# A graph gate with two unfolded chunks of twelve, its gathered sums copied by ScalarE, and its bias added to the query projection

### What is the reference?

```python
def _gate(h, q, Wg, bg, Wq, bq):
    B, L, F = q.shape
    N = h.shape[0] // B
    h3 = h.reshape(B, N, F)
    hg = jnp.einsum('bnf,gf->bng', h3, Wg[:, :F])
    qg = jnp.einsum('blf,gf->blg', q, Wg[:, F:]) + bg
    attn = jax.nn.sigmoid(hg[:, :, None, :] + qg[:, None, :, :])
    qi = jnp.einsum('bnlf,blf->bnf', attn, q)
    alpha = jax.nn.sigmoid(jnp.einsum('bnf,gf->bng', h3, Wq[:, :F]) + jnp.einsum('bnf,gf->bng', qi, Wq[:, F:]) + bq)
    hn = alpha * jnp.tanh(qi) + (1.0 - alpha) * h3
    return hn.reshape(B * N, F)
```

### What does the change do?

The sixth chunk of each graph is unfolded beside the twelfth, with the same split of its eight transposes. The copy of the gathered sums moves from VectorE to ScalarE. The bias `bg`, which the sigmoid added to every chunk, is added by VectorE to the query projection in PSUM, in three operations before the first layer; a row of 768 values is loaded to all partitions for it, into the space of `inv`, which is not yet in use.

```diff
-UNF = (CPB - 1,)
+UNF = (CPB // 2 - 1, CPB - 1)
 FOLDS = [k for k in range(CPB) if k not in UNF]
 NF = len(FOLDS)
...
             sp.dma_start(sel32[:], ins["sel"]).then_inc(S("ld_sel"), 16)
+            sp.dma_start(inv[:, :, :].rearrange("p r n -> p (r n)"), ins["bgrow"].partition_broadcast(P)).then_inc(S("ld_bg"), 16)
             sp.dma_start(bcol[:], ins["bcol"]).then_inc(S("ld_bcol"), 16)
...
             for j in range(3):
-                act.wait_ge(S("w_used"), QG + j + 1)
+                act.wait_ge(S("qg_sum"), j + 1)
                 act.copy(qgH[:, :, j * 256:(j + 1) * 256],
                          banks(2 * (j % 2), 2).rearrange("p (a b) -> p a b", b=256)).then_inc(S("qg_hi"), 1)
...
-                def sigmoids(c0, first_pair):
+                def sums(b, q, grp, par):
+
+                    act.wait_ge(S("qi_mm"), grp + 1)
+                    act.copy(th[:, 2 * q:2 * q + 2, bass.ds(b * NB, NB)], ps[:, 6 + par, 256:256 + 2 * NB]
+                             .rearrange("p (f n) -> p f n", n=NB)).then_inc(S("qi_ready"), 1)
+
+                def sigmoids(c0, b0, first_pair):
                     for k in range(2 * CPB):
-                        c, ft = c0 + k, k % CPB // 2
+                        c = c0 + k
                         act.wait_ge(S("z_ready"), c + 1)
                         z = banks(2 * (k % ZR), 2)
-                        act.activation(z, z, ACT.Sigmoid, bias=bcol[:, 12 + ft:13 + ft]).then_inc(S("sig_ready"), 1)
+                        act.activation(z, z, ACT.Sigmoid).then_inc(S("sig_ready"), 1)
                         j = k // GC - 2
                         if k % GC == 0 and (j >= 0 or not first_pair):
                             copy_sums(c0 + GC * (j + 1), j % 2)
+                        j = (k - 10) // GC
+                        if k % GC == 2 and (j >= 0 or not first_pair):
+                            sums(b0 + j // 3, j % 3, (b0 + g * B) * 3 + j, j % 2)
...
                 copy_sums(base + 8 * CPB - GC, 0)
+                sums(B - 1, 1, (g + 1) * B * 3 - 2, 0)
                 copy_sums(base + 8 * CPB, 1)
+                sums(B - 1, 2, (g + 1) * B * 3 - 1, 1)
...
+            bg = inv[:, :, :].rearrange("p r n -> p (r n)")
+            dve.wait_ge(S("ld_bg"), 16)
             for j in range(3):
-                dve.wait_ge(S("qg_hi"), j + 1)
                 q = banks(2 * (j % 2), 2).rearrange("p (a b) -> p a b", b=256)
                 cs = slice(j * 256, (j + 1) * 256)
+                dve.wait_ge(S("w_used"), QG + j + 1)
+                dve.tensor_tensor(q, q, bg[:, cs].unsqueeze(1).broadcast_to([P, QT, 256]), ALU.add).then_inc(S("qg_sum"), 1)
+                dve.wait_ge(S("qg_hi"), j + 1)
                 dve.tensor_tensor(qgL[:, :, cs], q, f(qgH[:, :, cs]), ALU.subtract).then_inc(S("qg_lo"), 1)
...
-                def sums(b, q, grp, par):
-
-                    dve.wait_ge(S("qi_mm"), grp + 1)
-                    dve.tensor_copy(th[:, 2 * q:2 * q + 2, bass.ds(b * NB, NB)], ps[:, 6 + par, 256:256 + 2 * NB]
-                                    .rearrange("p (f n) -> p f n", n=NB)).then_inc(S("qi_ready"), 1)
-
                 def graph_pair(c0, b0, first_pair):
                     for k in range(2 * CPB):
                         mul(c0 + k, k, b0 + k // CPB, not (first_pair and k < PR))
-                        j = (k - 9) // GC
-                        if k % GC == 1 and (j >= 0 or not first_pair):
-                            sums(b0 + j // 3, j % 3, (b0 + g * B) * 3 + j, j % 2)
```

More of the change, by code:

```diff
@@ L232, in build @@
         sems = {}
-        for name in """warm_ready ld_x ld_eye ld_const ld_sel ld_edge ld_q ld_bcol w_hi w_lo w_used chain achain pchain
+        for name in """warm_ready ld_x ld_eye ld_const ld_sel ld_edge ld_q ld_bcol ld_bg qg_sum w_hi w_lo w_used chain achain pchain
                 ln_var ln_std ln_h lnT lnH lnL edges_ready oh_ready src_ready oh_used counts_mm cr_ready cnt_ready
@@ L976, in sigmoids @@
                             copy_sums(c0 + GC * (j + 1), j % 2)
-                sigmoids(base, True)
+                        j = (k - 10) // GC
+                        if k % GC == 2 and (j >= 0 or not first_pair):
+                            sums(b0 + j // 3, j % 3, (b0 + g * B) * 3 + j, j % 2)
+                sigmoids(base, 0, True)
                 with act.Fori(1, B // 2) as bp:
-                    sigmoids(bp * (2 * CPB) + base, False)
+                    sigmoids(bp * (2 * CPB) + base, bp * 2, False)
                 copy_sums(base + 8 * CPB - GC, 0)
+                sums(B - 1, 1, (g + 1) * B * 3 - 2, 0)
                 copy_sums(base + 8 * CPB, 1)
+                sums(B - 1, 2, (g + 1) * B * 3 - 1, 1)
                 act.wait_ge(S("qi_ready"), 3 * B * (g + 1))
@@ L1464, in _ @@
                     graph_pair(bp * (2 * CPB) + base, bp * 2, False)
-                sums(B - 1, 1, (g + 1) * B * 3 - 2, 0)
-                sums(B - 1, 2, (g + 1) * B * 3 - 1, 1)
                 dve.wait_ge(S("qi_hi"), g + 1)
@@ L1881 @@
     bcol = np.zeros((P, 48 + NB), np.float32)
-    for c0, b in ((0, L0_gnn_b1), (6, L0_gnn_b2), (12, L0_gnn_bg), (18, L0_gnn_bq)):
+    for c0, b in ((0, L0_gnn_b1), (6, L0_gnn_b2), (18, L0_gnn_bq)):
         bcol[:, c0:c0 + KT] = a(b).reshape(KT, P).T
@@ L1897 @@
         "qT": a(L0_gnn_query_embs).reshape(B * LQ, KT, P).transpose(2, 1, 0),
-        "bcol": bcol,
+        "bcol": bcol, "bgrow": a(L0_gnn_bg),
         "weights": np.concatenate(stream),
```

### What did one profiled run look like?

How to read it: one execution, slowest core, us unless ns; L and a number is a source line. 1 busy time by engine, 2 the same in 40 slices (tenths; PEclk the granted TensorE clock), 3 DMA queues, 4 the chain that set the end, 5 groups by cost and what they waited for, 6 DMA issues and landing times.

```text
span 788.6 us, 13680 instructions
## 1 busy us (share of the span) xinstructions
PE 718.7 (91%) x5029; PEld 631.4 (80%) x5035; DVE 529.1 (67%) x850; ACT 444.7 (56%) x577; POOL 478.3 (61%) x268
## 2 busy tenths in 40 slices
PE   7999999879999999999899999997969999897997
PEld 3569999757777789999767777796959799697966
DVE  6971165579999953118399999836495667787363
ACT  3952442479999944432489999744343235364321
POOL 0003774579999967883599999967312348338720
PEclk9999999999999999999999999999888999999999
DMA  8031453333123114552431311145310445203201
GB/s 337 0 121 44 158 175 125 113 74 75 42 52 98 51 46 163 196 197 81 121 81 41 75 46 41 72 170 214 147 40 1 156 161 175 78 2 113 88 20 41
DMA packets 19636, 79.45 MB, mean 101 GB/s; under 512 B 3584, under 2 KB 4480, under 8 KB 19328
## 3 DMA queue, kind: packets, MB, share of 16 engines
q1 hardware_dynamic: 19008, 75.06, 29.2%
q10 hardware_dynamic: 576, 3.67, 1.2%
HBM read 65.35 MB, written 0.79 MB: 84 GB/s over the span
## 4 chain that ended last, share of the span: by engine, by line
PE 62%; DVE 23%; ACT 5%; issue 5%; POOL 3%; DMA 1%; DVEq 0%; POOLq 0%; SPq 0%; ACTq 0%
PE ps L291 12%; PE ps L293 11%; PE ps L292 11%; PE ps L553 9%; PE ps L570 7%; DVE prod L1445 5%; ACT ps L973 2%; PE ps L455 2%; PE ps L392 2%; POOL fold L1205 2%; DVE ru L1753 2%; PE ps L580 2%; DVE h2H L1299 1%; PE ps L456 1%; PE ps L532 1%
## 5 line engine op out<-in xcount | busy, mean ns | idle before, releaser
L1189 POOL TENSOR_TENSOR wL<-wraw,wH 128x1536 fp32r<-128x1536 f32 x67 | 238.8, 3567 | 227.8 <-ACT wH L871 196.7
L1205 POOL TENSOR_TENSOR fold<-prod 128x512 f32<-128x512 f32 x176 | 219.2, 1282 | 21.6 <-PE ps L570 14.3
L1445 DVE TENSOR_TENSOR prod<-ps,qT 128x1024 f32<-128x1024 f32 x192 | 223.6, 1218 | 12.7 <-PE ps L570 7.0
L973 ACT ACTIVATE ps<-ps,bcol 128x1024 f32<-128x1024 f32 x192 | 206.2, 1091 | 20.1 <-PE ps L553 19.5
L553 PE MATMUL ps<-sel,lhs 128*128 128x512 f32 x384 | 139.7, 447 | 18.3 <-DVE prod L1445 12.8
L871 ACT CAST wH<-wraw 128x1536 fp32r<-128x1536 f32 x70 | 103.3, 1478 | 51.4 <-PE ps L293 51.4
L291 PE MATMUL ps<-wH,hTH 128*128 128x256 f32 x384 | 109.9, 286 | 3.8 <-DVE hTL L1295 3.0
L570 PE MATMUL ps<-eye,fold 128*128 128x128 f32 x704 | 108.3, 277 | 2.5 <-POOL fold L1205 2.2
L292 PE MATMUL ps<-wL,hTH 128*128 128x256 f32 x384 | 109.5, 285 | 0.0
L293 PE MATMUL ps<-wH,hTL 128*128 128x256 f32 x384 | 109.5, 285 | 0.0
L570 PEld LDWEIGHTS ps<-eye,fold 128*128 128x128 f32 x704 | 88.5, 147 | 21.0 <-POOL fold L1205 2.1
(11 more groups left out here) (241 smaller groups left out, 1468.0 us busy)
## 6 DMA issues: line engine op xcount, KB each, us to landing
wraw<-in_weights SPq DMA_DIRECT2D x70, 768.0 KB, 4.3
lhs<-qgH SPq DMA_DIRECT2D x32, 96.0 KB, 2.8
lhs<-qgL SPq DMA_DIRECT2D x32, 96.0 KB, 2.4
lhs<-hgH SPq DMA_DIRECT2D x14, 192.0 KB, 2.7
lhs<-hgL SPq DMA_DIRECT2D x14, 192.0 KB, 3.1
arow<-in_att ACTq DMA_DIRECT2D x1, 2048.0 KB, 8.9
qT<-in_qT SPq DMA_DIRECT2D x1, 1536.0 KB, 8.6
arow<-in_att SPq DMA_DIRECT2D x2, 768.0 KB, 7.1
```

The lines of the kernel that those rows point to most:

```text
L973: act.activation(z, z, ACT.Sigmoid, bias=bcol[:, 12 + ft:13 + ft]).then_inc(S("sig_ready"), 1)
L1189: pool.tensor_tensor(wL[:, i % SPL, :], wraw[:, i % RAW, :], f(wH[:, i % SPL, :]), ALU.subtract)\
L1205: pool.tensor_tensor(fold[:, k % FR, :], src[:, 0:CH // 2], src[:, CH // 2:CH], ALU.add)\
L1445: dve.tensor_tensor(prod[:, k % PR, :].rearrange("p (l n) -> p l n", n=NB), banks(2 * (k % ZR), 2).rearrange("p (l n) -> p l n", n=NB), q. ...
```

### How long did it take before?

| | before |
|---|---|
| median of three runs | 788.48 us (784.87 to 790.5) |
| profiled execution, its own time | 790.42 us |
| its span | 788.6 us |
| granted TensorE clock, mean | 0.976 |
| TensorE busy | 718.7 us (91%) |
| VectorE busy | 529.1 us (67%) |
| GpSimd busy | 478.3 us (61%) |
| ScalarE busy | 444.7 us (56%) |
| 192 sigmoids of the gate, ScalarE | 206.2 us, 1091 ns each |
| 192 multiplies of the gate, VectorE | 223.6 us, 1218 ns each |
| 176 folds of the gate, GpSimd | 219.2 us, 1282 ns each |

### What was expected?

The prediction took VectorE to set the pace in the gate: 12 us lost to a second stall per graph minus 6 us gained from moved copies, about 6 us slower, so 793 us, between 784 and 799.

### Faster or slower?

New time over old: 1.0121, so slower.

The changed kernel takes 796.93 us (median, 796.73 to 800.54) against 787.17 us for the kernel before in the same comparison (784.87 to 790.5): 9.8 us slower, a ratio of 1.0121 (95% interval 1.0096 to 1.0146). The forecast was 793 us, range 784 to 799. The profiled execution took 797.02 us, span 795.1 us, with a mean granted TensorE clock of 0.977 (0.976 before).

A forecast was written before the change was run, and what follows sets the result against it.

The forecast's parts named there:

- VectorE sets the pace: In the gate: one graph takes VectorE 14.66 us: twelve multiplies at 1.14 us, three small copies, one stall of about 0.55 us.
- a buffer held by TensorE sets the stall: In the gate: the multiply four chunks after an unfolded one needs its buffer; about 0.55 us, about once per graph.
- the gather between the halves lengthens the new stall: At the second unfolded chunk: TensorE's 0.53 us gather between the transpose halves adds about 0.2 to 0.55, giving 0.75 us.
- the work taken from GpSimd brings nothing: In the gate: GpSimd saves a fold per graph, but no VectorE stall ends on a fold; nothing counted.
- the copies moved off VectorE: In the gate: three copies, each delaying the multiplies by about 0.13 us, leave VectorE; 6 us gained over 16 graphs.
- the price of the second unfolded chunk: In the gate: a second VectorE stall of 0.75 us per graph, 12 us over 16 graphs.
- a change within 1%: Whole kernel: the changed time lies within 1% of the kernel before; chance 0.67.
- the case that was given 0.22: Whole kernel: the change makes it slower by over 1%; chance 0.22.
- The other side that was allowed for: In the gate: TensorE catches up mid-graph, new stall only about 0.2 us (3 us in all), kernel about 785 us.
- ScalarE is not the cause: In the gate: ScalarE was held to have room for a 0.2 us copy every four chunks; counted 0.
- arguments that come late: In the gate, rival in the experiments: TensorE has more to do, arguments come late, the buffer does not matter; no chance given.
- the early addition of the bias: Before the first layer: the three bias additions lie before work that does not wait for them; counted 0.

### Why was the prediction right in direction and short in size?

**The main cause.** An unfolded chunk is one whose product GpSimd does not halve: TensorE takes all eight transposes from the product buffer itself, and VectorE cannot refill this buffer until the last is done. The kernel became 9.8 us slower because the second unfolded chunk gives VectorE a second wait for a product buffer in each of the 16 graph passes, 0.80 us on average, 12.9 us in all; the kernel before had one such wait per graph, some 0.55 us, from the twelfth chunk. With the second unfolded chunk as the only change the kernel took 801.34 us against 788.16 us (1.0195); with a separate buffer for the unfolded chunks and the rest of the change in place it took 777.74 us where the change as made takes 796.93 us. In that run both waits are gone, one gap of 0.17 us per graph is left, and the two passes of the gate together fell from 254.4 to 235.9 us. The separate buffer gives back 19.2 us, more than the change lost, because it also removes the wait that the kernel before already had.

**Right: VectorE sets the pace, and a buffer held by TensorE sets the stall.** A folded chunk's buffer is free once GpSimd has folded it, and no wait of VectorE's multiplies for a fold appears in any of these traces. An unfolded chunk's buffer is free only when TensorE, two steps behind and in its fixed order, has taken the second half of its transposes. The prediction read this from the single stall of the kernel before; that both waits go when the unfolded chunks have a buffer of their own (777.74 us) shows it.

**Right in kind, and close in size partly by luck: the gather between the halves lengthens the new stall.** The prediction put the new stall at the 0.55 us of the old one plus about 0.2 us for the gather (TensorE's sum of the copied partial sums over the remaining tokens), which is issued between the two halves of the sixth chunk's transposes: 0.75 us. It was 0.72 us in the graph whose timeline is shown, close to that sum, and 0.80 us on average. With the gather issued behind the second half it was 0.40 us on average and the kernel took 790.36 us. So the gather is worth 0.4 us, twice what was put down for it, and the stall without it is shorter than the 0.55 us that was carried over; the two misses offset each other. Why it is shorter than the old stall is not shown. About two thirds of the loss of the change lie in that one order of issue: 6.6 of 9.8 us.

**Right: the work taken from GpSimd brings nothing.** With 160 folds in place of 176 GpSimd's folding fell from 219.2 to 201.8 us, and the idle time ahead of the folds rose from 21.6 to 46.9 us.

**Mis-sized: the copies moved off VectorE.** The term that missed is "3 x 0.13 = 0.39 us per graph, over 16 graphs 6 us gained": the three small copies of the gathered sums were each counted at the 0.13 us by which they delay a multiply. With the copies moved and the bias added early, but one unfolded chunk as before, the kernel gained 2.8 us (785.35 against 788.16); in the profiled executions the two passes of the gate gained 1.7 us (245.0 to 243.3). The starts of the multiplies in that trace show where the rest went (means over the inner graphs of both passes). The three intervals that held a copy are 0.41 us shorter together. One of the copies stood just ahead of the old stall, and without it VectorE arrives earlier and waits for the same transposes, 0.67 us on average where it waited 0.50; the interval with the stall is 0.16 us longer. The intervals ahead of the eighth and the twelfth multiply are 0.14 us longer together. That leaves 0.12 us per graph, from 14.61 to 14.49 us. At the eighth and the twelfth multiply the chunk's own sigmoid ended 0.23 us before the start (median), the least of all twelve, so these two probably came up against the sigmoid; no run tests that.

**About right: the price of the second unfolded chunk.** It was put at 12 us. With the copies moved, as in the change, it cost 11.6 us (785.35 to 796.93); with the copies still on VectorE it cost 13.2 us. So the sum 12 - 6 = 6 became 11.6 - 2.8 = 8.8 us against the 788.16 us of 19 executions of the kernel before, or 9.8 us against the 787.17 us of the four in the first comparison. What made the forecast short is the gain put on the copies. It held a change within 1% to be the most likely (0.67); at 1.2% slower the outcome lies in the case that was given 0.22.

**The other side that was allowed for.** TensorE catching up in the middle of a graph would have left a stall of about 0.2 us and a faster kernel. It did not catch up: between the halves it had another chunk's arguments and the gather to do. With the gather out of the way the stall was still 0.40 us on average and the kernel 0.45% slower than before.

**ScalarE is not the cause,** though the profile names its sigmoid at 4.7 of the 10.2 us of VectorE's stalls between 180 and 335 us. The sigmoid named belongs to the next chunk and ends at the same moment. When the multiply behind the new wait started, its own sigmoid had ended 0.9 to 1.5 us before, in all sixteen graphs, and the second half of the transposes 0.11 to 0.22 us before. With the gather issued behind that half the multiply started 0.39 us before the sigmoid of the next chunk ended. With a buffer more these stalls went while ScalarE's and TensorE's work stayed as it was, which also excludes arguments that come late. Nor is the early addition of the bias the cause: the gate's first multiply started at 164.3 us against 163.6 us, and at 162.7 us where only the copies were moved and the bias added early.

The same reading is in the Trainium skill, "Perfetto Trace Analysis", section "Optimization Strategy": a gap that keeps repeating on the engine that should be saturated can mean too few buffers. This case agrees: about 0.7 us twice per graph on VectorE, gone with one buffer more.

### What carries over to other kernels?

When work moves from one engine to another, ask which engine then frees the buffer, how far behind it runs, and what stands ahead of that release in its fixed order; here one gather of TensorE ahead of a release cost 6.6 us, and one more buffer was worth 19.2 us and brought the kernel to 777.74 us, 10.4 us below the kernel before. An operation taken off the pacing engine just ahead of a wait of that engine only lengthens the wait, so count it only where no such wait follows; here a counted 6 us became 2.8 us. Check a named releaser by counting instructions: it may belong to the next step and end at the same time by chance.

### What was not expected of the hardware?

A sigmoid over 128x1024 took 1013 to 1014 ns on average in the runs without a bias operand and 1091 ns in those with a bias column per partition: 77 ns less, some 13 us of busy time in 192 of them (206.2 to 193.3 us). No run separates what it was worth to the kernel; together with the moved copies it was 2.8 us. The Trainium skill, "ScalarE: Activation LUTs", section "What ACT_TABLE_LOAD costs", puts a bias given as a per-partition operand at about 93 ns more than an immediate one; this trace agrees in kind, with 77 ns.
